# Stacking attention keys and queries by way of memory, in place of small transfers within SBUF, in an eight-core transformer block

## The chip, the cores and the metric

The kernel runs on all eight cores of one Trainium2 chip, each with its own inputs; the cores exchange nothing. The time is that of the device, in microseconds (us), of the slowest core. Engines: TensorE (PE in the profile; PEld is its weight load), VectorE (DVE), ScalarE (ACT), GpSimd (POOL) and SyncE (SP), whose queue (SPq) issues every transfer of this kernel.

## The reference

Eight sequences of 1024 tokens, 512 features wide, go through one block: attention with 16 heads of 32 after a layer norm, then a gated recurrent layer after another one, each added to its input.

```python
q, k, v = split(layernorm(x) @ in_proj.T)            # 16 heads of 32
attn = softmax(where(causal, q @ k.T / sqrt(32), -inf))
x = x + (attn @ v) @ out_proj.T
y = layernorm(x)
for t in range(8):                                   # over the 8 sequences
    f = sigmoid(y[t] @ wf.T + c @ uf.T + bf)
    i = sigmoid(y[t] @ wi.T + c @ ui.T + bi)
    c = f * c + i * tanh(y[t] @ wc.T + c @ uc.T + bc)
x = x + tanh(y @ wo.T + c @ uo.T + bo)
```

## The kernel before

Each core computes the keys and values of all tokens and the queries of its own 128 tokens of each sequence (every eighth). Matrix products are made with three passes over fp16 halves: a number is split into a high half (ScalarE's copy) and a low half (VectorE's subtraction), and high x high, high x low and low x high are added (PASSES).

Work goes in 32 groups n = 4 b + g: sequence b, and g of four groups of four heads (HG = 4, D = 32 features each). A group has eight units u, one for each 128 keys. `timeline()` writes one list of steps, and every engine runs its own part of the list in that order (`run`), so SyncE's queue is strictly in order: a step whose semaphore isn't there holds all later transfers.

For scores, the three passes are put into one: for each head, 96 partitions hold the keys' halves (high, high, low) under each other, and the queries' (high, low, high). So the halves must be moved across partitions. The keys of group n + 2 are computed during group n, at units 0 to 2: TensorE fills a bank, ScalarE copies the high half into the staging tile `kstage` ([128 partitions = 4 heads x 32 features, 2 halves, 1024 tokens]), VectorE subtracts for the low half (`keys_low`, semaphore `k_done`). Then SyncE, in its step `keys_low(n + 2, 1)` at unit 3, issues twelve transfers `ks<-kstage` (line 635): for each of four heads three, each from 32 partitions to 32 others, 2 KB a partition (64 KB). `qs<-qstage` (line 644) does the same once a sequence, in step `queries_low(b + 1)` at unit 0 of group g = 1, with twelve transfers of 32 KB. `ks` has three slots (K_SLOTS), `qs` two; `kstage` and `qstage` exist once.

TensorE uses the stacked keys of group n + 1 first in `max_chunk(n + 1, 0)` at unit 1 of group n (line 866, waiting for `k_stacked` and `q_stacked`), to find the row maxima, which VectorE reduces (L1453) and TensorE turns (L884, `max_rows`). ScalarE may overwrite `kstage` with the next group's high half (L1062) once `k_stacked` says that all twelve have landed.

Other steps in SyncE's list: `load_chunk` (xt<-in_x_t, 512 KB, L562), `load_tokens` (xs<-in_x_nat, 512 KB, L555), `token_moments`/`moments_in` (means and scales of a sequence out to memory and back to all partitions, 1024 KB, L612, L620), `load_piece` and `piece_low` (feed-forward weights in, their halves out, 256 KB, L572, L658), `load_ff` (these halves back, 1024 KB each, L683), and the attention's result out (L670, L674). At the start, `queries_low(0)` is followed in the list by `masks` (two pieces), `second_loads` (two chunks, two token pairs), and the moments of sequence 1.

After the 32 groups comes the recurrent part (from about 708 us), which uses neither keys nor queries.

Of the kernel before, what the change touches and what calls it, by code (L numbers as in the profile page):

```python
# [26 lines left out]
P = 128  # L27
B, T, E = 8, 1024, 512
H, D = 16, 32
# [36 lines left out]
PIECES = FF * EC  # L66
STACK_DMAS = 3 * HG

# [65 lines left out]
def timeline():  # L134
# [46 lines left out]
    add("keys_low", 0, 1)  # L181
    add("weight_low", 1)
    weights(2)
    add("queries", 0)
    add("weight_tops", 3)
    add("queries_low", 0)
    add("masks")
    add("second_loads")
    add("weight_low", 2)
# [6 lines left out]
    for t in range(TT):  # L196
        if t:
            add("values_low", 0, t - 1)
        second_batch(t - TT)
        for part in range(2):  # L200
            add("values_in", 0, t, part)
        if t == TT - 1:
            add("max_rows", 0)
        if t == 0:
            add("token_stats", 1, 2)
            add("token_stats", 1, 3)
            add("token_moments", 1)
            add("moments_in", 1)
            add("keys_low", 1, 1)
            add("fill_probabilities")  # L210
        if t == 3:
            add("weight_split", 3)
            add("weight_low", 3)
        if 2 <= t <= 4:
            add("max_chunk", 0, 2 * (t - 2))
            add("max_chunk", 0, 2 * (t - 2) + 1)
        if t == 6:
            add("max_parts", 0)
# [4 lines left out]
    for n in range(GROUPS):  # L223
        b, g = divmod(n, NG)
        for u in range(UNITS):
# [31 lines left out]
            if u in (1, 3) and n + 2 < GROUPS and (n, u) != (GROUPS - 3, 3):  # L257
                add("keys_low", n + 2, u // 2)
            if u in (5, 7) and b + 1 < B:
                add("values_low", b + 1, 2 * g + u // 6)  # L260
# [88 lines left out]
def build(nc, a):  # L349
    with ExitStack() as ctx:  # L350
# [13 lines left out]

        moments_dram = scratch("moments_dram", (B, 2, T), F32)
        x1_dram = scratch("x1_dram", (B, P, E), F32)
        x2_dram = scratch("x2_dram", (B, P, HL * EC * NQ), F16)
# [6 lines left out]
        ks = sb("ks", [P, K_SLOTS * HG * T], F16)  # L374
        qs = sb("qs", [P, 2, NG, HG, NQ], F16)
        v = sb("v", [P, 2 * TT * H * VW], F16)
# [105 lines left out]
        work_ready = sem("work_ready")  # L482
        k_high, k_done, k_stacked = sem("k_high"), sem("k_done"), sem("k_stacked")
        q_high, q_done, q_stacked = sem("q_high"), sem("q_done"), sem("q_stacked")
        v_high, v_done = sem("v_high"), sem("v_done")
# [57 lines left out]
        def _(sp):  # L543
# [79 lines left out]
            def keys_low(n, half):  # L623
                if half == 0:
                    return

                sp.wait_ge(k_done, 2 * n + 2)
                if n >= K_SLOTS:
                    sp.wait_ge(scores_ready, unit_index(n - K_SLOTS + 1, 0))
                elif n == K_SLOTS - 1:  # L630

                    sp.wait_ge(w_done, 3)
                for h in range(HG):
                    for r, l in enumerate((0, 0, 1)):
                        sp.dma_start(ks_v[r * D:(r + 1) * D, n % K_SLOTS, h], kstage_v[h * D:(h + 1) * D, l]  # L635
                                     ).then_inc(k_stacked, 16)

            def queries_low(b):
                sp.wait_ge(q_done, b + 1)
                if b >= 2:  # L640
                    sp.wait_ge(scores_ready, unit_index((b - 1) * NG, 0))
                for r, l in enumerate((0, 1, 0)):
                    for h in range(HG):
                        sp.dma_start(qs[r * D:(r + 1) * D, b % 2, :, h], qstage[h * D:(h + 1) * D, l]  # L644
                                     ).then_inc(q_stacked, 16)

# [69 lines left out]
            def output(b):  # L716
# [5 lines left out]
                 "moments_in": moments_in, "load_chunk": load_chunk, "keys_low": keys_low,  # L722
                 "queries_low": queries_low, "masks": masks, "piece_top": piece_top, "piece_low": piece_low,
                 "heads_norm": heads_norm, "add_own": add_own,
# [5 lines left out]
        def _(pe):  # L730
# [124 lines left out]
            def max_chunk(n, k):  # L855

                b, g = divmod(n, NG)
                part, h = MAX_PIECES[k]
                count = n * NMAX + k
                if k == 0:  # L860
                    pe.wait_ge(k_stacked, 16 * STACK_DMAS * (n + 1))
                    pe.wait_ge(q_stacked, 16 * STACK_DMAS * (b + 1))
                if count >= 2:
                    pe.wait_ge(max_read, count - 1)
                if part == "early":
                    nc.tensor.matmul(ps[:, MAXB + count % 2, :], qs[0:3 * D, b % 2, g, h, :],  # L866
                                     ks_v[0:3 * D, n % K_SLOTS, h, 0:HALF], start=True, stop=True).then_inc(max_ready, 1)
                    return

                for first, head in ((P // 2, h), (0, h + 2)):  # L870
                    last = nc.tensor.matmul(ps[first:first + P // 2, MAXB + count % 2, :], qs[0:3 * D, b % 2, g, head, LATE],  # L871
                                            ks_v[0:3 * D, n % K_SLOTS, head, HALF:T], start=True, stop=True,
                                            tile_position=(0, first), skip_group_check=True)
                last.then_inc(max_ready, 1)
# [13 lines left out]
            def scores(n, u):  # L888
# [12 lines left out]
                for h in range(HG):  # L901
                    nc.tensor.matmul(bank[:, h, 0:NQ - u * OWN], ks_v[:, n % K_SLOTS, h, u * P:(u + 1) * P],  # L902
                                     qs[:, b % 2, g, h, u * OWN:NQ], start=h == 0, stop=False, skip_group_check=True)
                nc.tensor.matmul(bank[:, :, 0:OWN], identb[:, :], mask_t[:, :, :], start=False, stop=True,  # L904
# [100 lines left out]
        def _(act):  # L1005
# [42 lines left out]
            def queries(b):  # L1048
                filled(USE["queries", b])
                if b:  # L1050
                    act.wait_ge(q_stacked, 16 * STACK_DMAS * b)
                nc.scalar.activation(qstage[:, 0], work(USE["queries", b]).rearrange("p (m q) -> p m q", m=NG),
                                     ACT.Copy).then_inc(q_high, 1)

            def keys(n, half, part):
# [4 lines left out]
                if n and half == 0:  # L1060
                    act.wait_ge(k_stacked, 16 * STACK_DMAS * n)
                nc.scalar.activation(kstage_v[:, 0, half * HALF:(half + 1) * HALF], work(use), ACT.Copy  # L1062
# [15 lines left out]
            def max_rows(n):  # L1078
                b, g = divmod(n, NG)
                use = USE["max_rows", n]  # L1080
                filled(use)
                nc.scalar.activation(qs[3 * D:P, b % 2, g], work(use)[3 * D:P, :].rearrange("p (h q) -> p h q", h=HG),  # L1082
                                     ACT.Copy).then_inc(max_in, 1)
# [220 lines left out]
        def _(dve):  # L1304
# [353 lines left out]
```

## Time and profile before

| | us |
|---|---|
| median of 3 runs | 864.35 (863.02 to 929.43) |
| profiled execution | 864.88 |
| its span, slowest core (6) | 863.1 |
| its span, other cores | 848.3 to 860.0 |
| attention groups, core 6 | about 98 to 708 |
| recurrent part, core 6 | about 708 to 863 |

The profile's page and the answers of the trace below are of core 6. Start times count from the span's start. A value in brackets at the end of a row of a timeline is the idle time of the engine just before, and what ended it. SyncE is all sequencer, so its rows give the time that issuing took, with waits inside a merged row included.

### The profile page before, as it was taken

The numbers are of one execution on the slowest core, as the hardware profiler recorded it, in microseconds if no ns is written. First come the engines' busy times: TensorE is split into PE (matmuls) and PEld (weight loads), VectorE is DVE, ScalarE is ACT, GpSimd is POOL, SyncE is SP. The second block draws the span as 40 slices with busy tenths as digits, with TensorE's granted clock in tenths as the row PEclk, the third lists the DMA queues.
The fourth block names the chain that finished last, engine by engine and source line by source line (L and its number), as shares of the span: only waits on it lengthen the run. The fifth ranks groups of instructions, "written<-read, shape, count | busy, mean of one in ns | idle before, by whom it ended". The sixth has DMA issues, their size and how long they took to land.

```text
span 863.1 us, 21208 instructions; the slowest of 8 cores (848.3 to 863.1 us)
## 1 busy us (share of the span) xinstructions
PE 744.4 (86%) x8343; PEld 479.7 (56%) x8343; DVE 545.2 (63%) x1226; ACT 464.3 (54%) x940; POOL 383.8 (44%) x372
## 2 busy tenths in 40 slices
PE   1569589899799879989998998999798898999992
PEld 1244255455456445545654554565454477999991
DVE  6784865885784877587858848765445414344347
ACT  3323444655675656576767757676565552223223
POOL 6314634974764665377557646843333230000002
PEclk9979798999999989999999999999999999999997
DMA  8627165655466464646665665644834600300002
GB/s 248 215 51 191 29 176 174 185 149 177 143 193 196 116 197 135 185 133 213 163 190 155 200 177 128 174 114 130 296 99 143 224 2 14 124 2 2 2 3 98
DMA packets 74659, 119.73 MB, mean 139 GB/s; under 512 B 26176, under 2 KB 37440, under 8 KB 72512
## 3 DMA queue, kind: packets, MB, share of 16 engines
q1 hardware_dynamic: 74560, 118.37, 46.6%
q8 instruction: 67, 1.10, 0.6%
q14 instruction: 32, 0.26, 0.1%
HBM read 75.28 MB, written 14.74 MB: 104 GB/s over the span
## 4 chain that ended last, share of the span: by engine, by line
PE 41%; SPq 19%; DVE 11%; POOL 9%; DMA 9%; issue 6%; ACT 5%; ACTq 0%; DVEq 0%; POOLq 0%
PE ps L788 32%; SPq L635 11%; SPq L644 5%; POOL xn L1272 3%; POOL pt L1279 3%; PE ps L920 3%; DMA xt<-in_x_t 2%; DMA piece<-in_w_ff 2%; PE ps L902 2%; DMA moments<-moments_dram 2%; PE ps L866 2%; DMA ks<-kstage 1%; DMA moments_dram<-token_moments 1%; POOL xt L1262 1%; PE ps L871 1%
## 5 line engine op out<-in xcount | busy, mean ns | idle before, releaser
L1279 POOL TENSOR_TENSOR pt<-p,pt 128x512 f16<-128x512 f32 (+7 forms) x256 | 205.5, 810 | 258.0 <-ACT p L1099 257.6
L788 PE MATMUL ps<-xn,w_in 128*128 128x512 f16 (+1 forms) x1152 | 220.0, 338 | 2.0 <-DVE xn L1359 1.8
L1453 DVE CUSTOM_DVE_ANT_0 unmaxed<-ps,mask_q 128x512 bf16<-128x512 f32 x192 | 130.6, 687 | 132.9 <-PE ps L866 88.2
L788 PE MATMUL ps<-w_in,xn 128*128 128x512 f16 x768 | 188.8, 385 | 1.9 <-DVE xn L1424 1.9
L1096 ACT ACTIVATE pt<-ps,exp_scale 128x512 f16<-128x512 f32 (+7 forms) x256 | 128.4, 501 | 99.9 <-PE ps L904 99.8
L788 PEld LDWEIGHTS ps<-xn,w_in 128*128 128x128 f16 x1152 | 97.2, 101 | 77.0 <-issue 10.9
L1099 ACT ACTIVATE p<-ps,exp_scale 128x512 f32<-128x512 f32 (+7 forms) x256 | 128.6, 502 | 12.0 <-POOL pt L1279 11.8
L920 PEld LDWEIGHTS ps<-v,pt 128*128 128x128 f16 x2048 | 94.9, 98 | 49.5 <-issue 5.6
L788 PEld LDWEIGHTS ps<-w_in,xn 128*128 128x128 f16 x768 | 68.9, 98 | 85.1 <-issue 17.0
L920 PE MATMUL ps<-v,pt 128*128 128x65 f16 x2048 | 105.3, 194 | 1.3 <-ACT o_raw L1107 0.6
L902 PE MATMUL ps<-qs,ks 128*128 128x128 f16 (+7 forms) x1024 | 78.8, 197 | 10.7 <-ACT qs L1082 9.9
L1156 ACT ACTIVATE xs<-ps,gate_bias,gate_scale 128x128 f32<-128x128 f32 x96 | 37.0, 454 | 81.2 <-PE ps L788 81.2
L788 PE MATMUL ps<-kstage,w_in 128*128 128x128 f16 x1152 | 69.5, 221 | 0.0
L788 PE MATMUL ps<-v,xn 128*128 128x128 f16 x1152 | 68.4, 219 | 0.0
L866 PE MATMUL ps<-ks,qs 96*128 96x512 f16 x128 | 49.4, 390 | 20.7 <-DMA ks<-kstage 18.9
L902 PEld LDWEIGHTS ps<-qs,ks 128*128 128x128 f16 x1024 | 52.7, 98 | 26.1 <-ACT qs L1082 20.4
L788 PEld LDWEIGHTS ps<-kstage,w_in 128*128 128x128 f16 x1152 | 66.6, 99 | 0.2
L1075 ACT ACTIVATE v<-ps 128x512 f16<-128x512 f32 x64 | 39.2, 612 | 49.0 <-PE ps L788 49.0
L788 PEld LDWEIGHTS ps<-v,xn 128*128 128x128 f16 x1152 | 65.4, 98 | 0.2
L1262 POOL TENSOR_TENSOR xt<-xt,moments 128x1024 f32<-128x1024 f32 x25 | 59.9, 2395 | 12.4 <-DMA moments<-moments_dram 6.6
L1294 POOL TENSOR_TENSOR pt<-pt,xt 128x512 f32<-128x512 f32 x4 | 6.0, 1504 | 129.3 <-ACT xt L1172 129.3
L1272 POOL TENSOR_TENSOR xn<-xt,xn 128x1024 f16<-128x1024 f32 x25 | 57.6, 2302 | 0.0
(140 smaller groups left out, 944.0 us busy)
## 6 DMA issues: line engine op xcount, KB each, us to landing
ks<-kstage SPq DMA_DIRECT2D x384, 64.0 KB, 2.0
piece<-in_w_ff SPq DMA_DIRECT2D x64, 256.0 KB, 4.2
xt<-in_x_t SPq DMA_DIRECT2D x26, 512.0 KB, 4.8
xs<-in_x_nat SPq DMA_DIRECT2D x24, 512.0 KB, 5.3
ff_dram<-piece_parts SPq DMA_DIRECT2D x32, 256.0 KB, 3.0
moments<-moments_dram SPq DMA_DIRECT2D x7, 1024.0 KB, 7.5
pt<-in_x_nat SPq DMA_DIRECT2D x8, 512.0 KB, 8.9
xn<-ff_dram SPq DMA_DIRECT2D x4, 1024.0 KB, 10.1
```

The source lines that it names most:

```text
L635: sp.dma_start(ks_v[r * D:(r + 1) * D, n % K_SLOTS, h], kstage_v[h * D:(h + 1) * D, l]).then_inc(k_stacked, 16)
L644: sp.dma_start(qs[r * D:(r + 1) * D, b % 2, :, h], qstage[h * D:(h + 1) * D, l]).then_inc(q_stacked, 16)
L788: last = nc.tensor.matmul(out, lhs(x, e), rhs(y, e), start=start and e == 0 and k == 0, stop=stop and e == EC - 1 and k == len(PASSES) - 1 ...
L866: nc.tensor.matmul(ps[:, MAXB + count % 2, :], qs[0:3 * D, b % 2, g, h, :], ks_v[0:3 * D, n % K_SLOTS, h, 0:HALF], start=True, stop=True). ...
L902: nc.tensor.matmul(bank[:, h, 0:NQ - u * OWN], ks_v[:, n % K_SLOTS, h, u * P:(u + 1) * P], qs[:, b % 2, g, h, u * OWN:NQ], start=h == 0, s ...
L920: last = nc.tensor.matmul(bank[:, h], pt_v[:, u, l, h, :], v_v[:, b % 2, u, g * HG + h, :], start=(u, h, l) == (0, 0, 0), stop=(u, h, l) = ...
L1096: nc.scalar.activation(pt_v[:, u, 0, :, u * OWN:NQ], bank, ACT.Exp, scale=exp_scale[:, 0:1])
L1099: nc.scalar.activation(p32[:, count % 2, :, 0:columns], bank, ACT.Exp, scale=exp_scale[:, 0:1]).then_inc(exp_done, 1)
L1262: nc.gpsimd.tensor_tensor(chunk_at(b, e), chunk_at(b, e), moments_v[:, 0], ALU.subtract).then_inc(centered, 1)
L1272: nc.gpsimd.tensor_tensor(xn_v[:, b % 2, 1, e], chunk_at(b, e), xn_v[:, b % 2, 0, e], ALU.subtract).then_inc(xn_done, 1)
L1279: nc.gpsimd.tensor_tensor(pt_v[:, u, 1, :, u * OWN:NQ], p32[:, count % 2, :, 0:NQ - u * OWN], pt_v[:, u, 0, :, u * OWN:NQ], ALU.subtract). ...
L1453: nc.vector.tensor_tensor_reduce(unmaxed[:, count % 2], ps[:, MAXB + count % 2, :], mask_q[:, half * HALF:(half + 1) * HALF], 1.0, MASKED, ...
```

## The change

In memory, `k_dram` and `q_dram` are added, two slots each. `keys_low(n, 1)` on SyncE now issues one store of the whole of `kstage` (512 KB, semaphore `k_stored`). A new step `keys_stack(n)` waits for the store and issues three loads, one for each 32 partitions of the stack, each with all four heads (256 KB, 2 KB runs). Queries go the same way (256 KB out, three loads of 128 KB). To make a load's target contiguous, `qs` is laid out head before group, and the matmuls and the copy that use it follow. ScalarE's next copies into the staging tiles and the recurrent part's start wait for `k_stored` or `q_stored` instead of `k_stacked` or `q_stacked`. The new steps stand in the list: `keys_stack(n + 2)` at unit 4 of group n (the store is at unit 3), `queries_stack(b + 1)` at unit 1 of group g = 1 (its store at unit 0); at the start, `keys_stack(0)` after `weight_low(1)`, `queries_stack(0)` between `masks` and `second_loads`, `keys_stack(1)` in the second tile of values.

```diff
-STACK_DMAS = 3 * HG
+STACK_DMAS = len(PASSES)
@@ timeline
     add("weight_low", 1)
+    add("keys_stack", 0)
...
     add("masks")
+    add("queries_stack", 0)
     add("second_loads")
...
+        if t == 1:
+            add("keys_stack", 1)
...
                 add("keys_low", n + 2, u // 2)
+            if u == 4 and n + 2 < GROUPS:
+                add("keys_stack", n + 2)
+            if (g, u) == (1, 1) and b + 1 < B:
+                add("queries_stack", b + 1)
@@ build
+        k_dram = scratch("k_dram", (2, P, HL, T), F16)
+        q_dram = scratch("q_dram", (2, P, HL, NG, NQ), F16)
-        qs = sb("qs", [P, 2, NG, HG, NQ], F16)
+        qs = sb("qs", [P, 2, HG, NG, NQ], F16)
@@ sync: keys_low
                 sp.wait_ge(k_done, 2 * n + 2)
+                if n >= 2:
+                    sp.wait_ge(k_stacked, 16 * STACK_DMAS * (n - 1))
+                sp.dma_start(k_dram[n % 2], kstage_v[:, :, :]).then_inc(k_stored, 16)
+
+            def keys_stack(n):
+
                 if n >= K_SLOTS:
                     sp.wait_ge(scores_ready, unit_index(n - K_SLOTS + 1, 0))
                 elif n == K_SLOTS - 1:
 
                     sp.wait_ge(w_done, 3)
-                for h in range(HG):
-                    for r, l in enumerate((0, 0, 1)):
-                        sp.dma_start(ks_v[r * D:(r + 1) * D, n % K_SLOTS, h], kstage_v[h * D:(h + 1) * D, l]
-                                     ).then_inc(k_stacked, 16)
+                sp.wait_ge(k_stored, 16 * (n + 1))
+                for r, l in enumerate((0, 0, 1)):
+                    sp.dma_start(ks_v[r * D:(r + 1) * D, n % K_SLOTS],
+                                 k_dram[n % 2, :, l].rearrange("(h d) t -> d h t", d=D)).then_inc(k_stacked, 16)
 
             def queries_low(b):
                 sp.wait_ge(q_done, b + 1)
                 if b >= 2:
+                    sp.wait_ge(q_stacked, 16 * STACK_DMAS * (b - 1))
+                sp.dma_start(q_dram[b % 2], qstage[:, :, :, :]).then_inc(q_stored, 16)
+
+            def queries_stack(b):
+                if b >= 2:
                     sp.wait_ge(scores_ready, unit_index((b - 1) * NG, 0))
+                sp.wait_ge(q_stored, 16 * (b + 1))
                 for r, l in enumerate((0, 1, 0)):
-                    for h in range(HG):
-                        sp.dma_start(qs[r * D:(r + 1) * D, b % 2, :, h], qstage[h * D:(h + 1) * D, l]
-                                     ).then_inc(q_stacked, 16)
+                    sp.dma_start(qs[r * D:(r + 1) * D, b % 2].rearrange("d h g q -> d h (g q)"),
+                                 q_dram[b % 2, :, l].rearrange("(h d) g q -> d h (g q)", d=D)).then_inc(q_stacked, 16)
@@ scalar: keys
                 if n and half == 0:
-                    act.wait_ge(k_stacked, 16 * STACK_DMAS * n)
+                    act.wait_ge(k_stored, 16 * n)
@@ scalar: queries
-                    act.wait_ge(q_stacked, 16 * STACK_DMAS * b)
+                    act.wait_ge(q_stored, 16 * b)
@@ vector: state_start
-                dve.wait_ge(k_stacked, 16 * STACK_DMAS * GROUPS)
+                dve.wait_ge(k_stored, 16 * GROUPS)
```

## Rows read from the trace of the kernel before

**Rows 1.** The page's part 1: busy us, share, instructions.

```profile
PE 744.4 (86%) x8343; PEld 479.7 (56%) x8343; DVE 545.2 (63%) x1226; ACT 464.3 (54%) x940; POOL 383.8 (44%) x372
```

**Rows 2.** The page's part 4: the chain that ended last, by line.

```profile
PE ps L788 32%; SPq L635 11%; SPq L644 5%; POOL xn L1272 3%; POOL pt L1279 3%; PE ps L920 3%; DMA xt<-in_x_t 2%; DMA piece<-in_w_ff 2%; PE ps L902 2%; DMA moments<-moments_dram 2%; PE ps L866 2%; DMA ks<-kstage 1%; DMA moments_dram<-token_moments 1%; POOL xt L1262 1%; PE ps L871 1%
```

**Rows 3.** Waits of PE, 98 to 708 us: total us, times, longest.

```profile
PE ps L866 <- DMA ks<-kstage: 18.9, 10, 4.4
...
PE ps L871 <- DVE mx L1453: 5.8, 5, 3.0
```

**Rows 4.** Timeline of SyncE, one sequence: start, us, instruction, count.

```profile
424.29 8.63 SPq L635 DMA_DIRECT2D ks<-kstage  x12
...
436.00 8.77 SPq L644 DMA_DIRECT2D qs<-qstage  x12
...
446.16 8.46 SPq L635 DMA_DIRECT2D ks<-kstage  x12
...
463.95 8.49 SPq L635 DMA_DIRECT2D ks<-kstage  x12
...
480.12 8.34 SPq L635 DMA_DIRECT2D ks<-kstage  x12
```

**Rows 5.** Timeline of PE: first use of each group's stacked keys.

```profile
434.47 0.39 PE L866 MATMUL ps<-ks,qs 96*128 96x512 f16 x1 [1.14 <-DMA ks<-kstage]
...
456.05 0.39 PE L866 MATMUL ps<-ks,qs 96*128 96x512 f16 x1 [2.31 <-DMA ks<-kstage]
...
474.35 0.38 PE L866 MATMUL ps<-ks,qs 96*128 96x512 f16 x1
...
490.43 0.38 PE L866 MATMUL ps<-ks,qs 96*128 96x512 f16 x1
```

**Rows 6.** Timeline of all engines, 440 to 470 us: keys of a second group done.

```profile
442.57 0.69 DVE L1434 TENSOR_TENSOR kstage<-ps,kstage 128x512 f16<-128x512 f32 x1
```

**Rows 7.** Transfer issues, whole span, then 412 to 489, then 656.8 to 657.3: median us to landing.

```profile
ks<-kstage SPq DMA_DIRECT2D x384, 64.0 KB, 2.0
...
xs<-in_x_nat SPq DMA_DIRECT2D x4, 512.0 KB, 5.6
...
piece<-in_w_ff SPq DMA_DIRECT2D x8, 256.0 KB, 4.8
...
x_dram<-x SPq DMA_DIRECT2D x1, 256.0 KB, 2.3
...
v<-x_dram SPq DMA_DIRECT2D x1, 256.0 KB, 2.9
```

**Rows 8.** The start: timeline of SyncE, chain of waits, timelines of POOL and PE.

```profile
57.67 7.75 SPq L644 DMA_DIRECT2D qs<-qstage  x12
...
68.78 10.28 DMA moments_dram<-token_moments
79.07 7.05 DMA moments<-moments_dram
...
77.89 4.07 POOL L1245 TENSOR_TENSOR w_o<-v,w_o 128x2048 f16<-128x2048 f32 x1 [6.43 <-ACT w_o L1016]
...
95.59 0.58 PE L884 MATMUL ps<-ident,mparts 128*128 128x128 f16 x4 [10.56 <-DVE mparts L1467]
```

**Rows 9.** Timelines of DVE and PE: a load of tokens that is late.

```profile
126.30 1.29 DVE L1327 BATCH_NORM_STATS2 stats<-xs 128x6 f32<-128x512 f32 x2 [7.35 <-DMA xs<-in_x_nat]
...
128.24 0.64 PE L871 MATMUL ps<-ks,qs 96*64 96x512 f16 x2 [2.96 <-DVE mx L1453]
```

**Rows 10.** Timelines of SyncE and PE, behind the feed-forward weights.

```profile
607.09 5.99 SPq L658 DMA_DIRECT2D ff_dram<-piece_parts  x1
...
624.90 0.61 PE L866 MATMUL ps<-ks,qs 96*128 96x512 f16 x1 [4.43 <-DMA ks<-kstage]
```

**Rows 11.** Busy time in a stretch: PE, PEld, DVE, ACT, POOL, then clock, DMA share, GB/s.

```profile
456.00:470.80 14.80, 13.11 (x138) 7.31 (x139) 13.00 (x24) 11.59 (x24) 11.83 (x11) 1.00 0.58 172
```

**Rows 12.** The page's part 3: packets, MB, share of the 16 transfer engines.

```profile
q1 hardware_dynamic: 74560, 118.37, 46.6%
```

More of the change, by code:

```diff
@@ L482, in build @@
         work_ready = sem("work_ready")
-        k_high, k_done, k_stacked = sem("k_high"), sem("k_done"), sem("k_stacked")
-        q_high, q_done, q_stacked = sem("q_high"), sem("q_done"), sem("q_stacked")
+        k_high, k_done, k_stored, k_stacked = sem("k_high"), sem("k_done"), sem("k_stored"), sem("k_stacked")
+        q_high, q_done, q_stored, q_stacked = sem("q_high"), sem("q_done"), sem("q_stored"), sem("q_stacked")
         v_high, v_done = sem("v_high"), sem("v_done")
@@ L722, in _ @@
                  "moments_in": moments_in, "load_chunk": load_chunk, "keys_low": keys_low,
-                 "queries_low": queries_low, "masks": masks, "piece_top": piece_top, "piece_low": piece_low,
+                 "keys_stack": keys_stack, "queries_low": queries_low, "queries_stack": queries_stack, "masks": masks, "piece_top": piece_top, "piece_low": piece_low,
                  "heads_norm": heads_norm, "add_own": add_own,
@@ L865, in max_chunk @@
                 if part == "early":
-                    nc.tensor.matmul(ps[:, MAXB + count % 2, :], qs[0:3 * D, b % 2, g, h, :],
+                    nc.tensor.matmul(ps[:, MAXB + count % 2, :], qs[0:3 * D, b % 2, h, g, :],
                                      ks_v[0:3 * D, n % K_SLOTS, h, 0:HALF], start=True, stop=True).then_inc(max_ready, 1)
@@ L870, in max_chunk @@
                 for first, head in ((P // 2, h), (0, h + 2)):
-                    last = nc.tensor.matmul(ps[first:first + P // 2, MAXB + count % 2, :], qs[0:3 * D, b % 2, g, head, LATE],
+                    last = nc.tensor.matmul(ps[first:first + P // 2, MAXB + count % 2, :], qs[0:3 * D, b % 2, head, g, LATE],
                                             ks_v[0:3 * D, n % K_SLOTS, head, HALF:T], start=True, stop=True,
@@ L902, in scores @@
                     nc.tensor.matmul(bank[:, h, 0:NQ - u * OWN], ks_v[:, n % K_SLOTS, h, u * P:(u + 1) * P],
-                                     qs[:, b % 2, g, h, u * OWN:NQ], start=h == 0, stop=False, skip_group_check=True)
+                                     qs[:, b % 2, h, g, u * OWN:NQ], start=h == 0, stop=False, skip_group_check=True)
                 nc.tensor.matmul(bank[:, :, 0:OWN], identb[:, :], mask_t[:, :, :], start=False, stop=True,
@@ L1081, in max_rows @@
                 filled(use)
-                nc.scalar.activation(qs[3 * D:P, b % 2, g], work(use)[3 * D:P, :].rearrange("p (h q) -> p h q", h=HG),
+                nc.scalar.activation(qs[3 * D:P, b % 2, :, g], work(use)[3 * D:P, :].rearrange("p (h q) -> p h q", h=HG),
                                      ACT.Copy).then_inc(max_in, 1)
```

## The prediction

> **What bounds the kernel now.** I read the page's list of engines first. TensorE is busy for 744.4 of 863.1 us [rows 1], so what a change elsewhere can win is part of the 119 us in which it isn't. Then the chain that ended last, by line: 16% of the span is SyncE's queue issuing the small transfers of lines 635 and 644, the very ones that the change touches [rows 2]. A share of the chain is not a gain, though: the chain takes the latest releaser at each step, and TensorE may be only a little behind. So the third view is what TensorE waited for between 98 and 708 us, the attention part. There it waited 18.9 us, ten times, for the stacked keys [rows 3]. The fourth is the timeline of SyncE's queue over one sequence (four groups of heads, 75.9 us), beside TensorE's and VectorE's.
>
> That timeline shows a fixed pattern [rows 4]. Twelve key transfers take 8.3 to 8.8 us to issue, about 0.70 us each, and the last lands 2.0 us after its issue [rows 7]: some 10.4 us from first issue to stacked keys. In the second group the queries' twelve (436.0 to 444.8) go first. VectorE finishes the keys at 442.57 + 0.69 = 443.3 [rows 6], but their first transfer goes out at 446.2 and TensorE, ready at 456.05 - 2.31 = 453.7, waits 2.3 us [rows 5]. In the first group the transfers go out at 424.3, TensorE is ready at 434.47 - 1.14 = 433.3 and waits 1.1 us. In the third and fourth it finds the keys there (474.35 and 490.43, no wait).
>
> **The change: what it removes.** 12 x 32 + 12 x 8 = 480 issues become 4 x 32 + 4 x 8 = 160. Per group the queue gives 4 x 0.6 = 2.4 us in place of 8.5 us; per sequence another 2.4 us in place of 8.8 us. The VectorE subtraction and the ScalarE copy that make the halves stay as they are. ScalarE's next copy into the staging tile waits for the store alone, so that wait only gets shorter.
>
> **What it adds** is a round trip: a store of 512 KB, a wait of SyncE for its landing, then three loads of 256 KB. No row of before shows a 512 KB store. From below it is bounded by the 256 KB store with a nearly idle queue, 2.3 us, from above by 512 KB loads in company, 5.6 us [rows 7]. I take 4.0, nearer to the middle since an x_t chunk is usually issued just ahead. The third load is issued 1.2 us behind the first and lands 2.9 us later if it has the queue for itself, 4.8 in company [rows 7]; I take 3.8, together 5.0. So the keys are stacked 9.0 us after the store's issue (bounds 6.4 and 11.6), against 10.4 before.
>
> What counts is the window between keys done and TensorE ready: 433.3 - 424.3 = 9.0 us in the first group, 453.7 - 443.3 = 10.4 in the second, 474.35 - 463.95 = 10.4 in the third, 490.43 - 480.12 = 10.3 in the fourth [rows 4 to 6]. At 9.0 us the second to fourth fit, the first just.
>
> Behind SyncE's new wait stand, in the order of the timeline, the next load of an x_t chunk, the moments, the pieces of the feed-forward weights. Each came behind 8.5 us of issuing; now behind about 4.0 + 1.8. So the wait takes nothing from them. Without it (a store that lands in 2.3) they would be 1.7 us earlier still.
>
> The Trainium skill, page "DMA: Bandwidth & Descriptors", section "Issuing engines are not separate DMA queues", says that a sequencer's time to start a transfer is usually small beside the transfer. By that rule the twelve would cost little more than one landing, and a store plus loads two of them, so the stacked keys would come later than now. The rows differ: twelve issues take 8.5 us and a landing 2.0.
>
> **The sum, from TensorE's waits.**
> (a) Stacked keys, 18.9 us in ten waits [rows 3]. One of 4.4 us (624.90) stands behind 4 MB of feed-forward weights, for which the queue's own issue at 607.09 took 5.99 us [rows 10]; store and loads meet the same, so I take no gain (up to 2 us of loss, since the loads are issued only when the store is through). Three are of the first-group kind, 1.1 us each or 3.2: the window of 9.0 is what I expect to need, so half, 1.6. The other six are of the second-group kind, 18.9 - 4.4 - 3.2 = 11.3, and go. Together 12.9.
> (b) The start. Behind the twelve query transfers (57.67 to 65.4) the queue issues 2.5 MB of loads and then the 8 KB of moments, which take 10.28 us behind them, then 7.05 us to come back. VectorE and GpSimd start on the second sequence at 86.2, and TensorE waits 10.6 us in all for it [rows 8]. New: the store, two piece loads, about 2.3 us until the store has landed, three loads; the big loads are issued some 4.4 us sooner. Even if the moments go out no sooner, what they queue behind drains 4.4 us sooner. GpSimd's last work before is done at 77.89 + 4.07 = 82.0 [rows 8], 4.2 us ahead of 86.2, so 4.2 us.
> (c) Late loads. Tokens issued behind twelve key transfers keep VectorE idle 7.35 us; TensorE then waits 2.96 us for it [rows 9]. They go out 8.5 - 4.0 - 1.8 = 2.7 us sooner. That wait is half of the 5.8 us that TensorE waits for VectorE's maxima in five places [rows 3]; I take 1.3 us for the others. Together 4.0.
>
> Not all of (a) and (c) comes back. After 456.05 VectorE is busy 13.0 of 14.8 us until TensorE next waits, for VectorE [rows 11]: a TensorE that comes 2.3 us sooner meets VectorE at its limit. I keep 0.6 of both: 0.6 x (12.9 + 4.0) = 10.1. With (b) 14.3.
>
> The added traffic: 16 MiB of keys and 2 of queries, 18.9 MB on 118.37 that took 46.6% of the transfer engines [rows 12], so 7% more of them, some tenths of a us at each load in company. I take 1 us for it. Sum 13.3.
>
> The profiled execution is reported with 864.9 us (span 863.1 and 1.8 around it), 0.5 above the median of 864.35. 864.9 - 13.3 = 851.6, less that 0.5: 851.
>
> **The rivals.**
> *More comes back.* SyncE's issuing is late for nearly everything it feeds; if VectorE, too, gets rid of the idle time that late loads give it, all of (a) and (c) comes back, and the 1.1 us waits fully: 14.5 + 4.0 + 4.2 = 22.7, so 842. For it: the 16% of the chain. Against it: rows 11.
> *Hidden anyway.* The waits move to VectorE and to the scaled maxima, and only the start and a little remain: 4.2 + 1 less 1, so 860. For it: TensorE waits for VectorE's maxima 5.8 us already [rows 3].
> *Slower: the round trip is longer than the windows.* SyncE waits for the store, and only then do the loads queue up, behind a chunk of 512 KB that was issued in between. At 11.6 us the four windows are missed by 2.6 + 1.2 + 1.2 + 1.3 = 6.3 us per sequence, where now it is 1.1 + 2.3 = 3.4. That is 2.9 x 7 = 20 us more and 2 at the weights; less 4.2 of the start and 3 of (c), some 880. It decides from where the misses reach 3.4: at 10.9 us (1.9 + 0.5 + 0.5 + 0.6). For it: loads of 256 KB beside others take 4.8 us, and all eight cores would do it at once. Against: the second and fourth groups' stores meet a nearly empty queue. The Trainium skill, page "DMA: Bandwidth & Descriptors", section "Latency and other measured facts", gives 0.2 us on average and 2 us at high load for an access to memory. By an estimate from that page, 1.8 us more on both legs, the round trip would be 12.6 us and this rival right.
> That the change doesn't do what it says I can exclude: the diff leaves no SBUF-to-SBUF stacking.
>
> **How the numbers follow.** Forecast 0.50 (846 to 857), more 0.22 (838 to 846), hidden 0.16 (857 to 866), slower 0.12 (866 to 890). The range of 8 in 10 leaves out a tenth on each side: 840 to 872. What a measurement can tell here is about 2%, 17 us. Faster by over 2% (under 847): all of "more" and a tenth of the forecast, 0.28. Slower by over 2% (over 881.6): half of "slower", 0.06. Within: 0.66.
>
> **What would show it.** Page after: 128 and 32 issues of the stack, SyncE's queue well under 16% of the chain. Store landing 4.0 us, loads 3.8 us; if their sum with 1.2 is over 10.9, the forecast fails on that term. TensorE's waits for the stacked keys: 18.9 to about 6 us, with the one at the weights left. The wait of 10.6 us at 95 us shorter by 4.2. VectorE's wait for tokens of 7.35 us about halved. If these hold but the span doesn't follow, the share of 0.6 was wrong, and TensorE's waits for VectorE have grown.

## The result and the profile after

| | before | changed |
|---|---|---|
| median, us | 863.68 (4 runs, 863.02 to 929.43) | 919.20 (4 runs, 908.74 to 921.37) |
| profiled execution, us | 864.88 | 908.74 |
| its span, slowest core, us | 863.1 | 906.6 |
| mean granted clock, all cores | 0.960 to 0.973 | 0.934 to 0.949 |

The ratio is 1.0599 (95% interval 1.0538 to 1.0661): six per cent slower, where I forecast one and a half faster. In some executions of either kernel the cores of a die show a lower granted clock and take longer (the 929.43 us); the ratios leave these out.

Parts 1 and 4 of the page of the changed kernel (busy time; the chain that ended last, by engine and line), to be held against [rows 1] and [rows 2]:

```profile
PE 764.8 (84%) x8343; PEld 488.0 (54%) x8343; DVE 543.4 (60%) x1226; ACT 464.7 (51%) x940; POOL 385.8 (43%) x372
...
PE 45%; DMA 20%; DVE 13%; POOL 8%; issue 6%; ACT 4%; SPq 3%; ACTq 0%; DVEq 0%; POOLq 0%
PE ps L809 36%; DMA ks<-k_dram 10%; DMA k_dram<-kstage 9%; PE ps L941 3%; POOL pt L1300 3%; POOL xn L1293 3%; DVE xt L1436 2%; PE ps L887 2%; PE ps L923 2%; PE ps L892 1%; SPq L651 1%; POOL token_moments L1273 1%; ACT p L1120 1%; PE ps L820 1%; DVE unmaxed L1474 1%
```

The queue's issuing is gone from the chain (19% to 3%), as forecast. Its place is taken by the landings of the new store and loads, 19% between them (each line is a share of the whole span). TensorE does the same 8343 matmuls, but is busy 20 us longer.

TensorE's waits (95 to 750 us) stand against [rows 3]: L887 is the changed kernel's number for the line 866 of before, L820 that of 799, L941 that of 920. The last line is of the kernel before (98 to 708 us): the wait for `parts`, the normalised rows that VectorE hands over for the second layer norm.

```profile
PE ps L887 <- DMA ks<-k_dram: 50.9, 15, 7.5
PE ps L820 <- DVE parts L1503: 14.6, 6, 2.9
...
PE ps L799 <- DVE parts L1482: 4.5, 3, 2.0
```

The ten waits for stacked keys, 18.9 us, have become fifteen, 50.9 us. Part 6 of the page gives the new transfers' size and median us to landing, to be held against [rows 7]:

```profile
ks<-k_dram SPq DMA_DIRECT2D x96, 256.0 KB, 4.8
k_dram<-kstage SPq DMA_DIRECT2D x32, 512.0 KB, 3.9
...
q_dram<-qstage SPq DMA_DIRECT2D x8, 256.0 KB, 8.8
```

The store's median is what I had taken (3.9 for 4.0), the loads' is 1.0 longer (4.8 for 3.8). Their sum with 1.2 is 9.9, below the 10.9 at which the forecast was to fail on this term: a median over groups hides what happened. The timeline of SyncE over one first, second and third group shows it, to be held against [rows 4]:

```profile
443.58 0.38 SPq L622 DMA_DIRECT2D moments_dram<-token_moments  x1
444.00 0.47 SPq L572 DMA_DIRECT2D xt<-in_x_t  x1
444.57 0.38 SPq L640 DMA_DIRECT2D k_dram<-kstage  x1
444.99 0.44 SPq L572 DMA_DIRECT2D xt<-in_x_t  x1
451.97 1.27 SPq L651 DMA_DIRECT2D ks<-k_dram  x3
453.35 0.38 SPq L630 DMA_DIRECT2D moments<-moments_dram  x1
...
455.83 0.68 SPq L658 DMA_DIRECT2D q_dram<-qstage  x1
464.32 1.27 SPq L665 DMA_DIRECT2D qs<-q_dram  x3
...
471.10 0.34 SPq L640 DMA_DIRECT2D k_dram<-kstage  x1
473.77 1.53 SPq L651 DMA_DIRECT2D ks<-k_dram  x3
...
490.87 0.33 SPq L572 DMA_DIRECT2D xt<-in_x_t  x1
...
491.77 0.38 SPq L640 DMA_DIRECT2D k_dram<-kstage  x1
494.58 0.72 SPq L572 DMA_DIRECT2D xt<-in_x_t  x1
498.98 1.27 SPq L651 DMA_DIRECT2D ks<-k_dram  x3
```

A chunk of 512 KB goes out just ahead of the store and another one right behind it. The store lands after 7.3 us instead of the 2.6 us that it takes at 471.10, with an idle queue. The loads go out at 452.0 and land at 459.3: 14.7 us from the store's issue, where I had put 9.0. In the second group the same round trip takes 8.4 us. In the third, with a chunk ahead and one between again, the store takes 7.1 us and the whole 12.8. The queries' store, behind the keys' loads, 1 MB of moments and three transfers of 256 KB, takes 8.4 us, and SyncE stands for it. TensorE at the end of the first group's round trip (timeline), and the busy time in five stretches (columns as in [rows 11]: PE, PEld, DVE, ACT, POOL, then granted clock, DMA share, GB/s):

```profile
459.31 0.61 PE L887 MATMUL ps<-ks,qs 96*128 96x512 f16 x1 [5.71 <-DMA ks<-k_dram]
```

```profile
451.40:459.30 7.90, 2.20 (x24) 1.35 (x24) 0.14 (x1) 3.52 (x6) 2.19 (x2) 0.96 0.74 172
459.30:462.00 2.70, 2.69 (x7) 1.08 (x8) 1.96 (x4) 0.00 (x0) 0.00 (x0) 0.50 1.00 390
462.00:465.00 3.00, 3.00 (x26) 2.12 (x25) 0.39 (x1) 1.57 (x3) 0.00 (x0) 0.50 0.46 173
465.00:468.00 3.00, 3.00 (x15) 1.29 (x13) 0.31 (x2) 1.00 (x2) 0.91 (x1) 0.92 0.79 231
```

This is the second part of the loss. The engine was idle for 5.71 us, and when the keys are there it goes on at a granted clock of 0.50, which is the lower of its two levels (1.2 of 2.4 GHz): the same matmul takes 0.61 us, against 0.39 in [rows 5]. It is back at full clock by about 465.5. Six us at half cost three more. Over the whole trace the two parts can be read apart, on the slowest core of each kernel: all of TensorE's waits together (90 to 770 us) went from 65.6 to 90.0 us, 24.4 more, and its busy time from 744.4 to 764.8, 20.4 more, for the same matmuls. The Trainium skill, page "TensorE: Matmul & The Clock Gate", section "Part 1: The HAM clock gate (the "warmup" mystery)", says that the slow clock is the default and that activity releases it. The trace agrees with it here: 0.50 after 5.71 us without a matmul, 1.00 again from 468.0 after the engine had worked on.

By group of this sequence (same columns), and after the gap the second and third group of a sequence of the kernel before:

```profile
432.80:451.40 18.60, 18.55 (x212) 11.58 (x212) 14.07 (x38) 13.30 (x27) 10.11 (x11) 1.00 0.66 198
451.40:479.40 28.00, 22.10 (x185) 11.99 (x186) 10.76 (x23) 12.32 (x25) 10.30 (x10) 0.88 0.66 195
479.40:501.00 21.60, 16.64 (x173) 9.20 (x174) 15.59 (x30) 14.51 (x28) 15.58 (x13) 1.00 0.48 141
501.00:518.70 17.70, 16.11 (x165) 9.05 (x166) 14.72 (x32) 12.13 (x25) 12.64 (x12) 1.00 0.79 231
...
431.10:451.60 20.50, 19.15 (x185) 10.68 (x186) 10.80 (x23) 12.19 (x25) 10.31 (x10) 1.00 0.67 197
451.60:472.30 20.70, 16.75 (x172) 9.43 (x173) 18.14 (x30) 14.39 (x28) 15.97 (x14) 1.00 0.52 150
```

In the kernel before, these four take 18.6, 20.5, 20.7 and 16.1 us. The second is 7.5 longer: 5.71 - 1.14 = 4.6 more of waiting, and 3 of the clock (busy 22.10 for 19.15). The third is 0.9 longer, though its wait of 2.31 for keys is gone: TensorE waits 2.5 us for `parts` there and 2.3 for the shifted queries. The fourth is 1.6 longer, 1.42 of it a wait for keys. The sequence is 10.0 longer. Over the whole, the first scores come 4.4 us sooner (94.2 for 98.6), the attention part from there to the last values is 49.5 longer (658.4 for 608.9), and the recurrent part 1.6 shorter: 43.5, the difference of the spans. The 4.4 us are those of the two slowest cores; on the mean of the eight, the first scores come 2.0 us sooner (94.9 for 97.0).

At the end of the attention part stand two more waits for keys, of 7.5 and 5.3 us, where the kernel before has 4.4 and 1.9. The one of 7.5 is behind the feed-forward weights (the store of 649.98 lands after 8.4 us). For the other, six loads of 256 KB (`v<-x_dram`, 689.83) now go out between the last store and its loads; in the kernel before they went out behind the twelve transfers (656.88, after 648.56).

### The profile page after: what moved, and what is told of

The parts are those of the page before. It is cut to its first block, busy times and chain, and to the rows that moved or that the text cites. A ratio compares the mean times of both kernels' runs of the same rounds, so it can differ in the third digit from the quotient of the medians.

```text
span 906.6 us, 20924 instructions; the slowest of 8 cores (889.0 to 906.6 us)
## 1 busy us (share of the span) xinstructions
PE 764.8 (84%) x8343; PEld 488.0 (54%) x8343; DVE 543.4 (60%) x1226; ACT 464.7 (51%) x940; POOL 385.8 (43%) x372
## 4 chain that ended last, share of the span: by engine, by line
PE 45%; DMA 20%; DVE 13%; POOL 8%; issue 6%; ACT 4%; SPq 3%; ACTq 0%; DVEq 0%; POOLq 0%
PE ps L809 36%; DMA ks<-k_dram 10%; DMA k_dram<-kstage 9%; PE ps L941 3%; POOL pt L1300 3%; POOL xn L1293 3%; DVE xt L1436 2%; PE ps L887 2%; PE ps L923 2%; PE ps L892 1%; SPq L651 1%; POOL token_moments L1273 1%; ACT p L1120 1%; PE ps L820 1%; DVE unmaxed L1474 1%
## 5 line engine op out<-in xcount | busy, mean ns | idle before, releaser
L809 PE MATMUL ps<-xn,w_in 128*128 128x512 f16 (+1 forms) x1152 | 232.1, 351 | 2.0 <-DVE xn L1380 1.8
L809 PE MATMUL ps<-w_in,xn 128*128 128x512 f16 x768 | 192.7, 391 | 0.9 <-DVE xn L1445 0.9
L809 PEld LDWEIGHTS ps<-xn,w_in 128*128 128x128 f16 x1152 | 99.9, 104 | 84.0 <-issue 23.3
L941 PEld LDWEIGHTS ps<-v,pt 128*128 128x128 f16 x2048 | 97.6, 100 | 50.7 <-issue 6.8
L941 PE MATMUL ps<-v,pt 128*128 128x65 f16 x2048 | 107.9, 196 | 1.3 <-POOL pt L1300 0.8
L887 PE MATMUL ps<-ks,qs 96*128 96x512 f16 x128 | 51.6, 407 | 50.9 <-DMA ks<-k_dram 50.9
```

The costliest lines, as they stand in the source:

```text
L809: last = nc.tensor.matmul(out, lhs(x, e), rhs(y, e), start=start and e == 0 and k == 0, stop=stop and e == EC - 1 and k == len(PASSES) - 1 ...
L941: last = nc.tensor.matmul(bank[:, h], pt_v[:, u, l, h, :], v_v[:, b % 2, u, g * HG + h, :], start=(u, h, l) == (0, 0, 0), stop=(u, h, l) = ...
```

## The experiments

Three theories stood at the start. All ratios are to runs of the kernel before, made beside the run in question. **Queue**: what is late is late by its place in the one queue, between the 512 KB chunks, and the wait is paid with the clock on top. **Queries**: SyncE's wait of 8.4 us for the queries' store holds up what stands behind it. **Traffic**: 18 MiB more through the transfer engines and memory cost as such.

**Keys alone by way of memory** (the queries' twelve transfers put back, with their waits):

```diff
-                sp.dma_start(q_dram[b % 2], qstage[:, :, :, :]).then_inc(q_stored, 16)
+                for r, l in enumerate((0, 1, 0)):
+                    for h in range(HG):
+                        sp.dma_start(qs[r * D:(r + 1) * D, b % 2, h], qstage[h * D:(h + 1) * D, l]).then_inc(q_stacked, 16)
```

> Keys go by way of memory, queries by twelve transfers within SBUF as in the kernel before. Three theories of the 6% loss. Queue: in the first and third groups of a sequence the keys' store and loads share the one queue with 512 KB chunk loads issued just ahead and between them, the round trip grows from 8.5 to 13 to 15 us, TensorE waits 4 to 6 us and goes on at half its clock: the loss is the keys', so 900 to 920 us, and TensorE's waits for ks stay near 50 us. Queries: SyncE's wait of 8.4 us for the queries' store holds all that stands behind it: then the time falls back to 865 to 880. Traffic: 16 of the 18 MiB of new stores remain: 905 to 920, like the first.

Ratio 1.0586 (1.0420 to 1.0752), median 920.2 us; TensorE's waits for the keys 51.9 us. The loss is the keys', as large as with both. The queries theory falls; queue and traffic both expected this.

**Queries alone by way of memory** (the keys' twelve transfers put back):

```diff
-                sp.wait_ge(k_stored, 16 * (n + 1))
-                for r, l in enumerate((0, 0, 1)):
-                    sp.dma_start(ks_v[r * D:(r + 1) * D, n % K_SLOTS],
-                                 k_dram[n % 2, :, l].rearrange("(h d) t -> d h t", d=D)).then_inc(k_stacked, 16)
+                for h in range(HG):
+                    for r, l in enumerate((0, 0, 1)):
+                        sp.dma_start(ks_v[r * D:(r + 1) * D, n % K_SLOTS, h], kstage_v[h * D:(h + 1) * D, l]
+                                     ).then_inc(k_stacked, 16)
```

> Queries go by way of memory, keys by twelve transfers within SBUF as in the kernel before. Queue: no keys are late; SyncE's wait for the queries' store (8.4 us, behind 1 MB of moments) takes the place of 8.7 us of issuing, the start gains the 4.4 us that it gained in the changed kernel: 856 to 866 us. Queries: the loss stays, 890 or more. Traffic: 2 of 18 MiB, so at most 6 us of the loss: 860 to 870.

The fastest of its four runs took 863.3 us, that of the kernel before beside it 863.0: too few runs for a small difference, but far from a loss of 6%. Waits for the keys 22.1 us. A better form of it, with ten runs, stands below.

**Chunk loads behind the keys' loads**:

```diff
-LOAD_FIRST_AT, LOAD_AFTER = (2, 4), 6
+LOAD_FIRST_AT, LOAD_AFTER = (5, 6), 6
...
-chunks[e - 2] + LOAD_AFTER)
+chunks[e - 2] + LOAD_AFTER + (2 if e == 3 else 0))
```

> The changed kernel with the four chunk loads of a sequence issued behind the keys' loads instead of just ahead of and between store and loads (units 5 and 6 of the first group instead of 2 and 4; the fourth at unit 6 of the third instead of 4). Nothing else moves. Queue: the store lands in 3 to 5 us instead of 7, TensorE's waits of 4 to 6 us in the first group and of 1.4 to 2.4 in the third fall below 2 us, their sum from 51 to under 25 us, and the kernel gains 20 to 35 us: 875 to 890 us. Queries: nothing but a few us, 910 to 920. Traffic: the same bytes, so 905 to 920.

The edit moves three of the four chunks. The third of a sequence stays where it was, at unit 2 of the third group (12 + 6 = 18), one unit ahead of that group's store.

Ratio 1.0332 (1.0207 to 1.0457), median 900.0 us: almost half of the loss goes by order alone, at the same bytes. It is in none of the three ranges, and the sum of waits fell only to 45.6 us. In the stretch that I followed (395 to 475 us), the store of the first group, at 437.4, landed in 3.1 us and TensorE then waited 0.3 us. The third group's store, with the chunk still ahead of it, landed in 5.9 us and TensorE waited 0.7. But the fourth group's keys, issued in the second behind the wait for the queries' store, were 3.6 us late, and the one behind the feed-forward weights 10.9.

**The queries' loads one group later**:

```diff
-            if (g, u) == (1, 1) and b + 1 < B:
+            if (g, u) == (2, 1) and b + 1 < B:
                 add("queries_stack", b + 1)
```

> The changed kernel with the step that waits for the queries' store and loads them one group later (unit 1 of the third group instead of unit 1 of the second), when the store has long landed. Queue: SyncE no longer stands for 8.4 us in the second group, but what comes behind isn't needed sooner; TensorE's waits for ks stay near 50 us; 905 to 920 us. Queries: the loss goes, 870 to 885. Traffic: no change.

Ratio 1.0548 (1.0456 to 1.0641), waits 50.1 us: as the queue theory has it. The interval overlaps that of the changed kernel.

**Both moves** (the edits of the last two together):

> Both moves in one: chunk loads behind the keys' loads, and the wait for the queries' store one group later. With the chunk loads moved alone, waits of 3.1 to 3.6 us remained in the second group, whose keys' store went out 2.5 us late behind the 8 us wait for the queries' store. Queue (order in the one queue decides): these go too, what remains are the waits behind the feed-forward weights (10.9, 6.0 and 2.1 us); TensorE's sum from 46 to 20 to 30 us; 875 to 888 us. If the two moves don't add up, since the round trip by itself is too long: 893 to 903, as with one.

Ratio 1.0284 (1.0249 to 1.0318), median 888.6 us; waits for the keys 37.0 us. It misses the expected range by a hair, and the waits are more than expected. Nor is it shown to be better than the chunks' move alone: the intervals overlap (1.0332 and 1.0284), and in the profiled runs the cores with a mean clock of 0.95 or more have spans of 872 to 880 us there and of 867 to 885 here, though the waits for keys are shorter here on the mean of those cores (41.5 and 32.8 us). So order isn't all: with the store now landing in 3.1 us in the median, the loads still take 4.7 each. The round trip at its shortest is about as long as the windows, so anything that comes between still shows.

**By halves of the tokens**: a longer window instead of a shorter trip.

```diff
-                if half == 0:
-                    return
-
-                sp.wait_ge(k_done, 2 * n + 2)
-                sp.dma_start(k_dram[n % 2], kstage_v[:, :, :]).then_inc(k_stored, 16)
+                sp.wait_ge(k_done, 2 * n + half + 1)
+                sp.dma_start(k_dram[n % 2, half], kstage_v[:, :, cols]).then_inc(k_stored[half], 16)
...
-            if u == 4 and n + 2 < GROUPS:
-                add("keys_stack", n + 2)
+            if u in (2, 4) and n + 2 < GROUPS:
+                add("keys_stack", n + 2, u // 2 - 1)
...
+                if k == 2:
+                    pe.wait_ge(k_stacked[1], 16 * STACK_DMAS * (n + 1))
```

> The changed kernel with store and loads made by halves of the tokens: the first 512 tokens stored at unit 1 and loaded at unit 2, the second at units 3 and 4 as before, and TensorE waits for the second half only at its third maxima. Same bytes, in 1 KB runs. The window of the first half is two units (some 4.6 us) longer at its start, that of the second as much at its end. Queue and length: the misses of 4 to 6 us in the first group and of 1.4 to 2.4 in the third vanish, though chunk loads stand where they stood; TensorE's waits for ks below 20 us, 866 to 885 us. Traffic (bytes and memory accesses as such make everything slower): no better than 895.

Ratio 0.9937 (0.9906 to 0.9968), median 859.2 us: better than I expected, and a little faster than the kernel before. Same bytes as the changed kernel, chunk loads where they stood: the traffic theory falls as the cause of the 6%. TensorE's waits between 90 and 720 us in this kernel:

```profile
PE ps L821 <- DVE parts L1506: 17.1, 7, 2.9
PE ps L908 <- DVE mparts L1491: 10.6, 5, 6.2
PE ps L926 <- ACT qs L1106: 10.3, 14, 2.8
...
PE ps L890 <- DMA ks<-k_dram: 3.5, 1, 3.5
```

Hardly a wait for the keys is left. Yet one sequence takes 75.9 us (sum of its four groups), exactly what it took before, when it had 3.4 us of waits for keys in it:

```profile
410.90:429.60 18.70, 18.64 (x214) 11.62 (x214) 15.09 (x40) 13.29 (x27) 10.09 (x11) 1.00 0.84 236
429.60:448.70 19.10, 18.92 (x185) 10.53 (x186) 10.71 (x23) 12.25 (x25) 10.45 (x10) 1.00 0.76 228
448.70:470.70 22.00, 18.13 (x172) 9.96 (x172) 15.40 (x29) 14.51 (x28) 15.55 (x13) 0.92 0.60 186
470.70:486.80 16.10, 16.07 (x165) 9.01 (x165) 14.13 (x30) 11.91 (x25) 11.76 (x12) 1.00 0.71 209
```

The second group is 1.4 shorter than before, the third 1.3 longer: TensorE now waits there for `parts`, the normalised rows that come by way of ScalarE, VectorE and GpSimd, at 456.86, and goes on at a lower clock (0.59 from 458 to 460 us, 0.71 to 463), which makes its busy time 1.4 longer (18.13 for 16.75):

```profile
456.86 0.61 PE L821 MATMUL ps<-ident,parts 128*128 128x128 f16 x8 [2.50 <-DVE parts L1506]
```

That is the step behind the keys. On the mean of the eight cores (90 to 770 us) the waits for keys fell from 17.5 to 5.6 us, and those for `parts` rose from 8.6 to 16.5: two thirds of what was won was lost at the next step. This kernel is 5.5 us faster than the one before beside it (859.2 for 864.7). The start accounts for 4.8 of that on the slowest cores (first scores at 93.8, for 98.6), for 2.8 on the mean of the eight. So hardly anything of the 18.9 us that the forecast set out to win came back. What it would have been without the stores, which this kernel also carries, no run shows.

**Halves and both moves** (the last three edits together):

> Halves, with the chunk loads behind the keys' loads and the queries' wait one group later. Queue and length: nothing of the keys is late except behind the feed-forward weights; the start's 4.4 us and the late loads are gained: 852 to 868 us, about the kernel before or a little faster. Traffic: 885 or more.

Ratio 1.0030 (1.0005 to 1.0055), median 867.9 us: within what I expected, but slower than halves alone. With the keys in time, the moves of chunks and queries no longer help. In this run TensorE waited once 7.2 us for GpSimd, which the kernel with halves doesn't; that it was the later chunk was not tested.

**The kernel before with one more store of 512 KB a group**, from a tile that no one writes and with no one waiting:

```diff
+                    sp.dma_start(k_dram[n % 2], w_o1[:, :, :, :].rearrange("p l e f -> p l (e f)")[:, 0:1]).then_inc(k_stored, 16)
```

> The kernel before with one more store of 512 KB to memory in each group from the third on, right behind the twelve transfers, from a tile that no one writes and with no one waiting for it (30 stores, 15 MiB). Traffic: if more bytes in the queue and in memory cost as such, most of the loss shows here: 880 to 905 us. Queue: what waits is late only by what stands right behind these stores (x_t chunks, moments), 0 to 8 us: 864 to 873 us.

Ratio 1.0103 (1.0065 to 1.0140), some 9 us, a sixth of the loss: median 872.7 us, at the top of the range of the queue theory and outside that of traffic. Bytes as such and the delay of what stands right behind the stores aren't told apart here; the waits for keys, on the mean of the cores, grew by 4.0 us. The traffic theory keeps at most these 9 us for the stores. The loads take the place of transfers that moved the same bytes before.

**The turn of the normalised rows one unit later**, with halves, and as a control in the kernel before:

```diff
-        "ln2_turn": (2, 2)}
+        "ln2_turn": (2, 3)}
```

> The kernel with halves, and TensorE's turn of the normalised rows one unit later (unit 3 of the third group instead of 2). With halves the waits for stacked keys were gone but for one of 3.5 us, yet a sequence still took 75.9 us, as in the kernel before, and TensorE now waited 2.5 to 2.9 us for VectorE's parts in each (17.1 us in seven). Next bound theory: this chain (ScalarE, VectorE, GpSimd from the projection to the parts) is what ended the gain; one unit later it is hidden: 12 to 15 us off 859, so 845 to 850. Rival: VectorE and GpSimd are full anyway, the wait goes to the maxima or the shifted queries: 856 to 862.

> The kernel before with the same turn one unit later, nothing else: the control. In it TensorE comes 2.3 us late for the keys just ahead of the turn and waits for the parts only 7 us in four places. Next bound theory: 3 to 6 us off 864. Rival (the turn's place is worth as much by itself): 12 to 15 us off.

With halves: 0.9870 (0.9806 to 0.9933), median 854.5 us. In the kernel before: 0.9959 (0.9932 to 0.9985), median 863.9, beside 866.7 for the kernel before unchanged. The wait for `parts` went from 17.1 to 2.5 us in the one and from 7 to 2.5 in the other, and some of it came back as waits for ScalarE's shifted queries (18.5 us for 10.3). So the gain of the control is in the range (3 to 6 us), and that with halves, 4.7 us by the medians (854.5 for 859.2), is less than the 12 to 15 hoped for; 854.5 lies between the two ranges. On the mean of the cores TensorE's waits together didn't shrink (53.3 us with halves, 54.5 with the turn later as well); what fell is its busy time, from 745.0 to 739.9 us, at a mean clock of 0.960 and 0.967. 0.987 is the lowest ratio found, though its interval overlaps that of halves alone.

**Stacked keys later on purpose, in the kernel before**: twelve small stores ahead of the first group's transfers.

```diff
+                if n % NG == 2:
+                    for j in range(12):
+                        sp.dma_start(spare_dram[j], w_o1[(j % HG) * D:(j % HG + 1) * D, 0, 0:2].rearrange("p e f -> p (e f)")
+                                     ).then_inc(spared, 16)
```

> The kernel before with twelve more small stores (64 KB, same form of issue, from a tile that no one writes) just ahead of the twelve key transfers in the first group of each sequence: the stacked keys come 8.5 us later there, eight times; TensorE waits about 9.6 us instead of 1.1. Clock theory: a wait of over some 4 us is paid with more than itself, since TensorE then runs 6.8 us at half its clock (3.4 us of work lost): 8 x (8.5 + 3.4) = 95 us more, 950 to 965. Plain theory: a wait costs itself: 8 x 8.5 = 68 us more, 920 to 935. Hidden theory (other engines catch up in a wait, so less than itself comes out): under 920.

Ratio 1.0592 (1.0538 to 1.0646), median 919.7 us: a loss of the size of the changed kernel's, without any keys going by way of memory. That the two are so near is chance. TensorE's waits (90 to 760 us):

```profile
PE ps L874 <- DMA ks<-kstage: 54.8, 17, 7.0
```

By its number the run falls just into "hidden" (under 920), but only since the waits were shorter than expected (6.4 us at 463.56, for 9.6), so the three ranges decide nothing. The price can be read instead: 54.8 - 18.9 = 35.9 us more of waiting for keys, and 51 us more by the ratio (0.0592 x 864). That is 1.4 us for each us waited, where "hidden" would have been below 1 and "plain" 1. The excess is busy time: in the profiled runs all waits together (90 to 770 us) grew by 36.6 us (65.6 to 102.2) and TensorE's busy time by 15.8 (744.4 to 760.2). In the stretch behind the wait at 463.56 the clock is down again:

```profile
463.50:470.50 7.00, 6.94 (x36) 3.72 (x37) 2.66 (x6) 4.23 (x7) 1.90 (x2) 0.57 0.91 268
```

**Queries alone by way of memory, their loads one group later** (the keys' transfers as in the run of the queries alone):

```diff
-            if (g, u) == (1, 1) and b + 1 < B:
+            if (g, u) == (2, 1) and b + 1 < B:
                 add("queries_stack", b + 1)
```

> Queries by way of memory with the wait for the store one group later, keys by twelve transfers as before. SyncE's queue loses 8.8 us of issuing ahead of the second group's keys, which were issued 2.9 us late and cost TensorE 2.3 us; the start gains its 4.4 us. If the steady part is bound by what follows the keys (the parts), only the start shows: 858 to 862. If the keys' waits counted: 845 to 852.

Ratio 0.9997 (0.9972 to 1.0023): no difference. TensorE's waits for keys are 15.9 us, those for `parts` 14.4, twice the 7 of before (90 to 760 us in both): taking the queries' 8.8 us of issuing out of the queue moved waits from one to the other. The first scores do come sooner (94.6 us on the mean of the eight cores, for 97.0), but the median shows nothing of it. It missed both ranges.

## Why the prediction was wrong

**The bound.** That TensorE has 119 us of idle time and that the queue's issuing is often late was right. That the waits of 18.9 us could be won was wrong in the main: with halves they were gone but for 4, and a sequence took 75.9 us as before. I had kept 0.6 of them; next to nothing came back, as two thirds turned into waits for `parts`. How much of that the stores' own cost hides is open.

**What the change removes.** 320 issues fewer and the queue off the chain: right, 19% to 3%.

**The round trip: the step that failed.** I had put the store at 4.0 us and the loads at 5.0, one number for all groups. Followed group by group in the sequence from 432.8 us, the trip takes 14.7, 8.4, 12.8 and 8.7 us, against windows of 9.0, 10.4, 10.4 and 10.3. The second and fourth fit, as forecast. The first and third have chunk loads around them, which stood in the timeline that I had read and in the list of steps: `load_chunk` at units 2 and 4, the store at 3, the loads at 4. The sum knew one chunk ahead. The second, which SyncE issues between the store and the wait for it, stands only in the rival "slower", and without a price of its own: there, too, one number was put on all four groups. The stores took 7.3 and 7.1 us for my 4.0, the loads 7.3 and 5.6 for my 5.0. My upper bound, 11.6, was itself too low by 3 us. That the lateness is what cost the time is shown from both sides: with three chunks moved almost half of the loss went, with the window longer all of it, and keys made late without any memory cost 6% again.

**The loads.** Three loads need 5.4 to 5.7 us in the groups where little else was in the queue, not 5.0. The price of 2.9 us was from a load to 128 partitions, and these go to 32 each; whether that is the reason was not tested.

**The waits at the end.** For the one behind the feed-forward weights I had taken no gain and up to 2 us of loss. It and the last one are 7.5 and 5.3 us, for 4.4 and 1.9 before: 6.5 us more of waiting, a second place where the trip was longer than I had put it.

**What stands behind SyncE's new wait.** That it "takes nothing from them" was wrong in the second group: the queries' store took 8.4 us behind the keys' loads and the moments. It cost little, if anything (ratio 1.0548 with that wait moved, for 1.0599, with intervals that overlap).

**What a wait costs.** The rival "slower" had the mechanism: SyncE waits, and the loads queue up behind a chunk issued in between. Its misses of 6.3 us per sequence are near the 7.1 measured (5.71 and 1.42), but by luck: it spread them over four groups, and they fell in two. It made 880 of it, for it priced them one to one, and put nothing on the clock. The measured price is 10.0 us per sequence for 3.7 more of waiting for keys: the half clock adds 3 after the long wait, and the waits for `parts` and shifted queries in the third group most of the rest. With the late stack in the kernel before, it is 1.4 over the whole. That, and my chance of 0.12 for it, put 919 outside the range.

**The start.** The first scores at 94.2 for 98.6, and the wait of [rows 8] 3.7 us for 10.6: 4.4 us for the 4.2 forecast. The direction was right; that the size fits holds for the slowest cores of the two profiled runs, and on the mean of the eight it is 2.0. **The late tokens.** VectorE's 7.35 us of [rows 9] became 6.1, not half.

**Traffic.** I took 1 us; 30 more stores cost some 9 in the kernel before, with what they delay.

The Trainium skill, page "DMA: Bandwidth & Descriptors", section "Issuing engines are not separate DMA queues", says that a sequencer's time to start a transfer is usually small beside the transfer itself. Here one issue of a 64 KB transfer took 0.70 us beside a landing of 2.0, and twelve in a row 8.5. The conclusion that I had drawn from it, that the stacked keys come later, came true in the first and third groups (14.7 and 12.8 us, for 10.4 before), but by the chunks in the queue; in the second and fourth they came sooner (8.4 and 8.7).

## What to carry to other kernels

Before a transfer inside the chip is turned into a store, a wait and a load, follow each of its places in the queue by itself: what is issued ahead, what between. A median over places says nothing about the one that is late. And when a wait for data is to be taken away, look what the engine would wait for next; make the window longer (here by halves) rather than count on the shorter trip.

## What the runs showed of the hardware

In this kernel a wait of TensorE of 5 to 6 us was paid about one and a half times (7.5 us for 4.6 more of waiting in the group with the wait of 5.71; 1.4 for each us over the whole with the late stack): after it the engine went on at a granted clock of 0.50 for some 6 us (0.61 us for a matmul of 0.39), and the mean clock of the slowest core fell from 0.961 to 0.936. Shorter waits were followed by the low clock as well, and not always at once: in the changed kernel's trace the first matmul behind waits of 3.79 and 4.22 us still took 0.39 us, and the granted clock was 0.50 about a us later. With halves the clock fell to 0.59 after a wait of 2.50 us. The length of the wait alone doesn't decide it: in the kernel before, the clock fell to 0.50 after a wait of 2.49 us (that ended at 379.2) and stayed at 1.00 after one of 2.53 (532.2).

A store of 512 KB to memory lands in 2.6 us with an idle queue, and in 7.3 with a 512 KB chunk issued 0.6 us ahead and one 0.4 us behind: what is issued behind delays it, too, or so it seems (that wasn't tried by itself). A store of 256 KB behind the keys' loads (768 KB), 1 MB of moments and three transfers of 256 KB took 8.4 us.
